# One-hots of the edge loops made by ScalarE from broadcast rows, and one TensorE tile instead of two in odd groups

## The chip, the cores and the metric

One core of a Trainium2 chip runs the whole program in one launch. The metric is the device time of that launch in microseconds; the median of three runs is given, and beside it the time of the execution that was profiled.

## The reference

A graph neural network of four layers on 3125 nodes with 64 features. The graph has 103125 edges (50000 pairs in both directions and a loop on every node), sorted by destination. After each layer the result is added to the input and normalised (`_layernorm`). The two layers that the change touches run over the edges:

```python
# layer 0
x = jnp.concatenate([h[src], h[dst], e], axis=1)
m = jax.nn.relu(x @ W1 + b1) @ W2 + b2
h_new = jax.ops.segment_sum(m, dst, num_segments=h.shape[0])
# layer 1
msg = jax.nn.relu(x[src] + edge_attr @ We + be)
aggr = jax.ops.segment_sum(msg, dst, num_segments=x.shape[0])
```

Layer 1 then has a small perceptron on the nodes. Layers 2 and 3 are 3 and 10 propagations of the form `segment_sum(norm * x[row], col)`; the kernel does them as products with a dense matrix of edge weights, which it builds during the two edge loops and stores in HBM.

## The kernel before

Edges are taken in 101 superblocks of 1024, eight tiles of 128 edges each. Since W1 is linear, layer 0 multiplies nodes first: each edge needs a row P[src] of one product, a row Q[dst] of another and its own weight times one row of W1. Layer 1 needs a row of the node table and a product of the edge's 32 attributes. `edge_loop` (L410) runs the superblocks of a layer on every engine, with buffers 0 and 1 in turn: even superblocks (b = 0) and odd ones (b = 1), "groups" below. Each engine has a list of instructions of its own, in the order written in its `superblock` function, and semaphores join them.

The rows of the source nodes are fetched in two ways. `TILES` (L74) says which of the eight tiles TensorE takes: tiles 6 and 7, in even and in odd groups. The other six are GpSimd's: six indirect DMAs (L645) that read 128 rows each by the indices in `idx`, once the sums of the superblock two before are done (they free the buffer G) and the indices have landed. TensorE takes a tile by multiplication with a one-hot: the source number is split into a high and a low part; the code of the low part (0 to 639) is broadcast over the partitions by SP (L495, 128 x 256), VectorE compares it with the five slices of 128 (`source_one_hot`, L808, 128 x 1280 for two tiles, into SOH), TensorE multiplies by the node table (`gather`, L1413: five slices times three parts of the table, so 15 matmuls of 128 x 320 a tile), and VectorE keeps the one of five blocks that the high part names (`select`, L815) and adds it into place (L819).

Per superblock the engines do, in this order:

- SP: indices (L500) once the add of the superblock two before is done, the code of the next one (L495); in layer 0 it reads a base from memory and loads two half tiles of Q rows into QD (L508), in layer 1 the attributes (L512); then three loads of records for the dense matrix (L520), each behind a base read from memory (L517).
- VectorE: the low half of a piece of the dense matrix (`pair_low`, L830 to L832), the add of fetched and multiplied rows (L858), one-hots of the destinations (L798, over 47 columns, and the weight beside them, L802), the outer half of the dense piece (L839 to L846), `select` of the next superblock, the sum into the node aggregate (L869), and `source_one_hot` of the superblock after that.
- ScalarE: ReLU (L1228), in layer 0 `product_copy` (L1223), and two copies of the dense piece (L1237, L1238).
- TensorE: in layer 0 four transposes (L1389) that turn the destinations' one-hots into OHT (copied out of PSUM by `product_copy`), sums over the destinations (L1425, eight matmuls), products of the next superblock (L1400 with OHT and QD in layer 0, L1404 in layer 1), the dense piece (L1436, twelve), `gather` of the superblock after that.

Layer 0's loop runs from about 36 to 1180 us, layer 1's from about 1220 to 2258 us, the dense products after that.

## Time and profile before

| | |
|---|---|
| median of 3 runs | 3354.52 us (3352.54 to 3356.98) |
| the profiled execution | 3358.99 us |
| its span, mean granted clock of TensorE | 3357.2 us, 0.937 |
| busy: PE, PEld, DVE, ACT, POOL | 84%, 55%, 53%, 12%, 35% |
| the chain that ended last, by engine | PE 46%, unknown queue 23%, issue 12%, DVE 11% |
| costliest lines (busy us) | L1589 (dense products) 896.6; L1413 896.7; L645 574.7 and 573.2 |

PE is TensorE, PEld its loads of weights, DVE is VectorE, ACT ScalarE, POOL GpSimd; SPq is the queue of SP's instructions. In a row of the timeline stand the start, the length, the engine, the line of the kernel, the instruction with its output and inputs and how many were grouped; in brackets how long the engine had been idle and what released it. "remote" is a releaser that the profile can't name, "issue" is time in which nothing that the profile shows was waited for. A share of busy time is a mean over the span: the two edge loops and the dense stage have to be read apart.

### The profile page before, as it was taken

To read this page: it belongs to the slowest core of one execution; us is meant where nothing else is said; L and a number is where in the kernel's file an instruction comes from. 1 tells how busy PE (TensorE), PEld (TensorE's weight loads), DVE (VectorE), ACT (ScalarE), POOL (GpSimd) and SP (SyncE) were. 2 spreads that over 40 slices of the span, in tenths; PEclk is the share of its full clock that TensorE was granted. 3 is DMA by queue.
4 is the path that set the end of the run, shared out by engine and by line. 5 is a ranking of instruction groups with operands and counts; after the bars stand their busy time and mean duration, and the time that the engine had idled before them with its cause. 6 is when DMAs were issued, how large, how long until landed. Compare 5 with 4: busy or idle time off the path is not lost.

```text
span 3357.2 us, 59891 instructions
## 1 busy us (share of the span) xinstructions
PE 2806.0 (84%) x18663; PEld 1849.7 (55%) x18663; DVE 1773.6 (53%) x3579; ACT 390.8 (12%) x835; POOL 1161.3 (35%) x1229
## 2 busy tenths in 40 slices
PE   6788888888888858777877778874996999999997
PEld 4676766776766746666666666663332333333332
DVE  4566666666666647766777667764843111111112
ACT  2111111111111111111111111111000000000000
POOL 4454545554554525555555555540000000000000
PEclk9888989989889969999999999995998999999999
DMA  4122222222112222222222222221996998989896
GB/s 103 28 47 45 46 46 46 46 45 46 41 39 46 45 50 59 59 58 58 60 59 59 59 59 60 59 53 51 360 349 238 346 350 315 353 315 351 307 353 229
DMA packets 405485, 448.17 MB, mean 133 GB/s; under 512 B 183567, under 2 KB 222581, under 8 KB 402154
## 3 DMA queue, kind: packets, MB, share of 16 engines
q1 hardware_dynamic: 352698, 377.18, 35.1%
q0 software_dynamic: 38784, 39.79, 6.3%
q10 hardware_dynamic: 13920, 30.00, 2.4%
q8 instruction: 63, 1.03, 0.1%
q14 instruction: 20, 0.16, 0.0%
HBM read 416.44 MB, written 30.36 MB: 133 GB/s over the span
## 4 chain that ended last, share of the span: by engine, by line
PE 46%; another core or an unknown queue 23%; issue 12%; DVE 11%; DVEq 3%; ACT 2%; DMA 2%; ACTq 0%; SPq 0%
PE bank L1589 25%; PE bank L1413 8%; PE bank L1436 4%; PE bank L1400 2%; DVE arena L858 2%; PE bank L1425 2%; PE bank L1564 2%; DVEq L851 1%; PE bank L1593 1%; DVE arena L798 1%; DVE arena L808 1%; DVE bank L815 1%; DVE arena L832 1%; DVE arena L819 1%
## 5 line engine op out<-in xcount | busy, mean ns | idle before, releaser
L1589 PE MATMUL bank<-arena 128*64 128x512 f32 (+1 forms) x4368 | 896.6, 546 | 81.4 <-DVE arena L1060 33.3
L1413 PE MATMUL bank<-arena 128*128 128x320 bf16 x6090 | 896.7, 304 | 78.4 <-DVE arena L808 44.1
L1413 PEld LDWEIGHTS bank<-arena 128*128 128x128 bf16 x6090 | 598.5, 100 | 347.7 <-DVE arena L808 53.2
L645 POOL DMA_INDIRECT arena<-d_p,arena x606 | 574.7, 948 | 581.0 <-DMA arena<-in_src 216.9
L645 POOL DMA_INDIRECT arena<-d_t,arena x606 | 573.2, 946 | 505.3 <-issue 223.7
L1589 PEld LDWEIGHTS bank<-arena 128*64 128x64 f32 x4368 | 315.8, 136 | 572.1 <-issue 491.5
L815 DVE SCALAR_TENSOR_TENSOR bank<-arena,bank 128x320 f32<-128x320 f32 x404 | 210.4, 553 | 698.0 <-remote 554.2
L1425 PE MATMUL bank<-arena 128*65 128x47 f32 x3232 | 276.0, 233 | 213.0 <-issue 197.8
L1436 PE MATMUL bank<-arena 128*128 128x150 f32 x2352 | 392.6, 323 | 1.3 <-issue 1.2
L1436 PEld LDWEIGHTS bank<-arena 128*128 128x128 f32 x2352 | 376.5, 219 | 8.6 <-issue 3.0
L1425 PEld LDWEIGHTS bank<-arena 128*65 128x65 f32 x3232 | 243.6, 139 | 247.0 <-issue 223.0
L1105 DVE TENSOR_TENSOR arena<-bank,arena 128x256 f32<-128x256 f32 (+1 forms) x70 | 27.8, 398 | 631.9 <-PE bank L1564 631.9
L808 DVE TENSOR_TENSOR arena<-arena,bank 128x1280 bf16<-128x1280 f32 x203 | 299.4, 1475 | 0.0
L846 DVE TENSOR_TENSOR arena<-arena,bank 128x900 f32<-128x900 f32 x196 | 214.4, 1094 | 6.8
L1237 ACT ACTIVATE arena<-bank 128x144 f32 x192 | 55.9, 291 | 1220.0 <-issue 534.6
L1400 PE MATMUL bank<-arena 96*128 96x128 f32 x808 | 145.2, 335 | 54.2 <-ACT arena L1223 48.5
L831 DVE TENSOR_TENSOR arena<-arena,bank 128x768 f32<-128x768 f32 x196 | 184.8, 943 | 0.0
L819 DVE TENSOR_REDUCE arena<-bank 128x64 f32<-128x320 f32 x404 | 178.5, 484 | 0.0
L1400 PEld LDWEIGHTS bank<-arena 96*128 96x128 f32 x808 | 123.2, 233 | 68.8 <-issue 67.3
L1228 ACT ACTIVATE arena<-arena 128x512 f32<-128x512 f32 x202 | 129.6, 642 | 266.2 <-issue 156.0
L1404 PE MATMUL bank<-arena 128*128 128x256 f32 x404 | 120.2, 409 | 43.2 <-DMA arena<-in_edge_attr 24.8
L1326 ACT ACTIVATE arena<-bank 128x512 f32<-128x512 f32 x78 | 46.8, 600 | 900.6 <-PE bank L1593 900.6
(190 smaller groups left out, 1582.6 us busy)
## 6 DMA issues: line engine op xcount, KB each, us to landing
arena<-d_w SPq DMA_DIRECT2D x312, 1024.0 KB, 8.8
arena<-d_code SPq DMA_DIRECT2D x203, 128.0 KB
d_w<-arena ACTq DMA_DIRECT2D x24, 1024.0 KB
arena<-in_edge_attr SPq DMA_DIRECT2D x101, 128.0 KB
arena<-d_p,arena POOLq DMA_INDIRECT x606
arena<-d_t,arena POOLq DMA_INDIRECT x606
arena<-d_rec SPq DMA_DIRECT2D x588, 4.0 KB
arena<-in_src SPq DMA_DIRECT2D x202, 4.0 KB
```

The costliest lines, as they stand in the source:

```text
L645: g.indirect_dma_start(G[:, b, j, 0:F], None, table, bass.IndirectOffsetOnAxis(ap=idx[:, b, j:j + 1], axis=0)).then_inc(r.g[b], 16)
L808: d.tensor_tensor(SOH[:, 0:n], codes[:, b, GT - n:GT].unsqueeze(2).to_broadcast([P, n, SLICES, P]), qtab.unsqueeze(1).unsqueeze(3).to_broa ...
L815: d.scalar_tensor_tensor(psY[z], iota[:, 0:SLICES].unsqueeze(2).to_broadcast([P, SLICES, F]), hiS[:, tile - 8 + GT, ds(i, 1)], psY[z], ALU ...
L819: d.tensor_reduce(G[:, b, tile, 0:F], psY[z].rearrange("p r f -> p f r"), AX, ALU.add).then_inc(r.sel, 1)
L831: d.tensor_tensor(alo[:, b], bc(0, P), iotaP.unsqueeze(1).to_broadcast([P, PT, P]), ALU.is_equal).then_inc(s.pair_step, 1)
L846: d.tensor_tensor(outer[:, b].rearrange("p t (c j) -> p t c j", j=WIN), hi1.unsqueeze(3).to_broadcast([P, PT, NB, WIN]), dsel.unsqueeze(2) ...
L1228: a.activation(rows_, rows_, ACT.Relu).then_inc(r.relu[b], 1)
L1400: last = t.matmul(psPre[:, P * j:P * j + P], OHT[:, b, P * j:P * j + P], QD[:, b, :], start=True, stop=True)
L1413: last = t.matmul(psY[g], SOH[:, g, a_, :], X[:, a_, z, :, :], start=a_ == z == 0, stop=a_ == SLICES - 1 and z == PARTS - 1)
L1425: last = t.matmul(psSeg[0:F + 1, 64 * b:64 * b + SPAN], G[:, b, j, 0:F + 1], OH[:, b, j, 0:SPAN], start=j == 0, stop=j == 7)
L1436: last = t.matmul(prod[:, :, STEP * w:STEP * w + WIN], alo[:, b, TPW * w + j, :], outer[:, b, TPW * w + j, :].rearrange("p (c j) -> p c j" ...
L1589: last = t.matmul(banks[t_ % 4][F * (n % 2):F * (n % 2) + F, 0:w_], old[:, n, :], right, start=n < 2, stop=False)
```

## The change

1. `TILES` becomes ((6, 7), (7,)): in odd groups TensorE fetches one tile and GpSimd seven.
2. `source_one_hot` goes from VectorE to ScalarE. It takes |code - q| by five activations (Abs with a pointer as bias, one for each slice, 128 x 256 in even groups and 128 x 128 in odd), then 1 - 2|..| through one Relu over all slices (1280 or 640 columns). It stands behind the ReLU of the superblock and waits for the code and for the matmuls of the next superblock, which read the one buffer.
3. In layer 0 the transposes and `product_copy` go. SP broadcasts the destinations of four tiles over 48 partitions, twice, and loads the two rows of weights below them, from arrays that the host lays out; ScalarE makes the one-hots out of these rows in place (`one_hot_rows`: Abs and Relu, 96 x 512), ahead of the ReLU. QD has 48 rows a half. VectorE no longer copies the weight beside the one-hots of layer 0.
4. TensorE's gather waits for the one-hots (six signals a superblock) and, new, for the selection of the superblock before. The weights by edge are prepared in the unsorted path alone, which these inputs don't take.

```diff
-TILES = ((6, 7), (6, 7))
+TILES = ((6, 7), (7,))
...
             def load_code(r, i, b):
-                sp.wait_ge(r.soh, i)
+                sp.wait_ge(r.soh, (SLICES + 1) * (i - 1) + 1)
...
                     for half in range(2):
-                        sp.dma_start(QD[(SPAN + 1) * half:(SPAN + 1) * half + SPAN, b, F * half:F * half + F],
-                                     d_q[ds(base, SPAN), :]).then_inc(r.qd[b], 16)
+                        sp.dma_start(OHT[ROWS * half:ROWS * half + ROWS, b, :].bitcast(i32),
+                                     dst_rows[ds(i, 1), half, :].to_broadcast([ROWS, 4 * P])).then_inc(r.row[b], 16)
+                    sp.dma_start(OHT[2 * ROWS:KROW, b, :], ew1_rows[ds(i, 1), :, :].rearrange("o z e -> (o z) e")).then_inc(r.row[b], 16)
+                    for half in range(2):
+                        sp.dma_start(QD[ROWS * half:ROWS * half + ROWS, b, F * half:F * half + F],
+                                     d_q[ds(base, ROWS), :]).then_inc(r.qd[b], 16)
...
+            def one_hot_rows(r, i, h, b):
+
+                act.wait_ge(r.row[b], 48 * (h + 1))
+                spot = OHT[0:2 * ROWS, b, :]
+                a.activation(spot, spot.bitcast(i32), ACT.Abs, bias=biasT[:, ds(i, 1)]).then_inc(r.oht[b], 1)
+                act.wait_ge(r.oht[b], 2 * h + 1)
+                a.activation(spot, spot, ACT.Relu, bias=ones[0:2 * ROWS, :], scale=-2.0).then_inc(r.oht[b], 1)
+
+            def source_one_hot(r, i, h, b, before):
+
+                n = len(TILES[b])
+                act.wait_ge(r.code[b], 16 * (h + 1))
+                if before is not None:
+                    act.wait_ge(r.y, before)
+                for a_ in range(SLICES):
+                    a.activation(SOH[:, 0:n, a_, :], codes[:, b, GT - n:GT, :], ACT.Abs, bias=minusq[:, a_:a_ + 1]).then_inc(r.soh, 1)
+                act.wait_ge(r.soh, (SLICES + 1) * i + SLICES + 1)
+                a.activation(SOH[:, 0:n], SOH[:, 0:n], ACT.Relu, bias=ones, scale=-2.0).then_inc(r.soh, 1)
...
             def superblock(r, i, h, b, k, kh, q, mb, qh, more):
+                hn, bn = following(h, b)
+                if more and r is R[0]:
+                    one_hot_rows(r, i + 1, hn, bn)
                 act.wait_ge(r.add[b], h + 1 + 1)
                 rows_ = G[:, b, :, 0:F]
                 a.activation(rows_, rows_, ACT.Relu).then_inc(r.relu[b], 1)
-                hn, bn = following(h, b)
-                if more and r is R[0]:
-                    product_copy(r, hn, bn)
+                if exists(r, i + 2):
+                    source_one_hot(r, i + 2, h + 1, b, fetched(hn, bn) + len(TILES[bn]))
...
-            def gather(r, i, b):
-
-                pe.wait_ge(r.soh, i + 1 + 1)
+            def gather(r, i, b, before):
+
+                pe.wait_ge(r.soh, (SLICES + 1) * (i + 1) + 1)
+                if before is not None:
+                    pe.wait_ge(r.sel, 2 * before)
```

How the instructions move, at three places of layer 0's loop. A row is the line in the kernel's file, the instruction, and its output and inputs with their shape; ISA and REGISTER_ALU are waits and address arithmetic. The file of the change has other line numbers.

ScalarE, an even superblock, before, from the ReLU (L1228) over `product_copy` (L1223) to the copies of the dense piece:

```order
L1228 ACTIVATE arena<-arena 128x8x64
L1222 REGISTER_ALU
L1223 ACTIVATE arena<-bank 96x512
L1233 REGISTER_ALU
L1236 ISA
L1237 ISA
L1237 ACTIVATE arena<-bank 128x9x16
L1238 ISA
L1238 ACTIVATE arena<-bank 128x16x16
```

and now, from the two passes over the rows (L1220, L1222) over the ReLU (L1241) to the one-hots of the source (L1231, L1233):

```order
L1220 ACTIVATE arena<-arena 96x512
L1221 REGISTER_ALU
L1222 ACTIVATE arena<-arena 96x512
L1239 REGISTER_ALU
L1241 ACTIVATE arena<-arena 128x8x64
L1227 REGISTER_ALU
L1229 ISA
L1231 ACTIVATE arena<-arena 128x2x128 x5
L1232 ISA
L1233 ACTIVATE arena<-arena 128x1280
```

One copy is gone, and eight activations have come, two ahead of the ReLU and six behind it; the copies of the dense piece now come after these.

TensorE, an odd superblock, before, from the transposes (L1389) over the sums (L1425), products (L1400) and dense piece (L1436) to the gather (L1413):

```order
L1389 MATMUL bank<-arena 96x128 x4
L1425 MATMUL bank<-arena 65x47 x8
L1395 REGISTER_ALU
L1398 REGISTER_ALU
L1400 MATMUL bank<-arena 128x128 x4
L1436 MATMUL bank<-arena 128x25x6 x6
L1409 REGISTER_ALU
L1413 MATMUL bank<-arena 128x320 x30
```

and now (sums L1434, products L1410, dense piece L1445, gather L1425):

```order
L1434 MATMUL bank<-arena 65x47 x8
L1405 REGISTER_ALU
L1407 REGISTER_ALU
L1408 REGISTER_ALU
L1410 MATMUL bank<-arena 128x128 x4
L1445 MATMUL bank<-arena 128x25x6 x6
L1419 ISA
L1421 ISA
L1425 MATMUL bank<-arena 128x320 x15
```

The transposes are gone, and the gather has 15 matmuls in place of 30; one more wait stands ahead of it.

SP, one superblock, before, from the code (L495) over the base to the Q rows (L508):

```order
L495 ISA
L495 DMA arena<-d_code 128x256
L504 ISA
L504 TENSOR_LOAD arena
L504 ISA x2
L508 ISA
L508 DMA arena<-d_q 47x64 x2
```

and now (code L498, base L507, destination rows L511, weights L513, Q rows L515):

```order
L498 ISA
L498 DMA arena<-d_code 128x256
L507 ISA
L507 TENSOR_LOAD arena
L507 ISA x2
L511 DMA arena<-in_dst_rows 48x512
L511 ISA
L511 DMA arena<-in_dst_rows 48x512
L513 DMA arena<-in_ew_rows 2x512
L515 ISA
L515 DMA arena<-d_q 48x64 x2
```

Three transfers have come between the base and the Q rows; the record loads and the next indices follow behind.

## Rows read from the trace of the kernel before

**Rows 1.** Busy time by stretch: us, PE, PEld, DVE, ACT, POOL busy, PEclk, DMA share, GB/s.
```profile
100.00:1100.00 1000.00, 845.11 (x6262) 695.90 (x6261) 637.71 (x1344) 158.91 (x356) 509.30 (x539) 0.90 0.20 44
1300.00:2200.00 900.00, 720.12 (x5465) 567.29 (x5465) 623.79 (x1323) 108.17 (x266) 500.85 (x530) 0.99 0.26 59
...
2600.00:3000.00 400.00, 386.01 (x2078) 146.50 (x2080) 60.10 (x152) 19.94 (x37) 0.00 (x0) 0.98 0.95 333
```

**Rows 2.** Timeline of GpSimd in layer 1: start, length, instruction, idle time before it.
```profile
1503.56 0.95 POOL L645 DMA_INDIRECT arena<-d_t,arena  x1 [2.50 <-issue]
...
1509.81 0.94 POOL L645 DMA_INDIRECT arena<-d_t,arena  x1 [0.30 <-issue]
1513.31 0.95 POOL L645 DMA_INDIRECT arena<-d_t,arena  x1 [2.55 <-PE bank L1425]
```

**Rows 3.** Timeline of layer 1 beside them, all engines.
```profile
1505.72 4.32 PE L1413 MATMUL bank<-arena 128*128 128x320 bf16 x30 [1.02 <-DVE arena L808]
...
1512.41 1.01 DVE L815 SCALAR_TENSOR_TENSOR bank<-arena,bank 128x320 f32<-128x320 f32 x2 [2.98 <-remote]
...
1515.28 0.29 ACT L1237 ACTIVATE arena<-bank 128x144 f32 x1 [7.17 <-issue]
1515.47 0.39 ACT L1238 ACTIVATE arena<-bank 128x256 f32 x1
...
1515.77 0.45 PE L1413 MATMUL bank<-arena 128*128 128x320 bf16 x2 [0.73 <-issue]
```

**Rows 4.** The longest waits of VectorE and GpSimd, 60 to 2258 us.
```profile
DVE bank L815 <- remote: 549.5, 174, 8.1
...
POOL arena L645 <- DMA arena<-in_src: 381.6, 78, 46.9
...
POOL arena L645 <- PE bank L1425: 282.6, 82, 14.2
```

**Rows 5.** Timeline of GpSimd in layer 0.
```profile
708.02 0.94 POOL L645 DMA_INDIRECT arena<-d_p,arena  x1 [0.30 <-issue]
712.75 0.95 POOL L645 DMA_INDIRECT arena<-d_p,arena  x1 [3.79 <-DMA arena<-in_src]
```

**Rows 6.** Timeline of SP's transfers in layer 0.
```profile
703.14 7.26 SPq L520 DMA_DIRECT2D arena<-d_rec  x3
710.45 0.33 SPq L500 DMA_DIRECT2D arena<-in_src  x1
...
714.07 7.26 SPq L520 DMA_DIRECT2D arena<-d_rec  x3
```

**Rows 7.** Timeline of layer 0 beside them, all engines.
```profile
708.98 0.24 PE L1425 MATMUL bank<-arena 128*65 128x47 f32 x1 [0.54 <-issue]
...
710.44 0.84 PE L1425 MATMUL bank<-arena 128*65 128x47 f32 x11 [0.48 <-issue]
...
710.64 1.01 DVE L815 SCALAR_TENSOR_TENSOR bank<-arena,bank 128x320 f32<-128x320 f32 x2 [3.96 <-remote]
...
716.39 0.64 ACT L1228 ACTIVATE arena<-arena 128x512 f32<-128x512 f32 x1
```

**Rows 8.** ScalarE's groups by shape: busy us, mean ns, idle time before.
```profile
L1228 ACT ACTIVATE arena<-arena 128x512 f32<-128x512 f32 x202 | 129.6, 642 | 266.2 <-issue 156.0 <-DVE arena L858 104.8 <-ACT arena L1238 4.9
...
L1188 ACT ACTIVATE arena<-arena 128x1600 bf16<-128x1600 f32 x6 | 9.2, 1536 | 12.2 <-DVE arena L986 4.6 <-DVE arena L791 3.8 <-DVE arena L789 3.7
L1307 ACT ACTIVATE arena<-bank,arena 64x512 f32<-64x512 f32 x6 | 4.1, 684 | 24.4 <-PE bank L1540 24.4
L1185 ACT ACTIVATE arena<-bank 128x512 f32<-128x512 f32 x6 | 3.5, 596 | 5.0 <-PE bank L1371 5.0
```

**Rows 9.** Timeline at the end of layer 1: fetches and selections.
```profile
2242.08 0.55 DVE L815 SCALAR_TENSOR_TENSOR bank<-arena,bank 128x320 f32<-128x320 f32 x1
...
2242.66 0.95 POOL L645 DMA_INDIRECT arena<-d_t,arena  x1 [0.30 <-issue]
...
2245.12 0.56 DVE L815 SCALAR_TENSOR_TENSOR bank<-arena,bank 128x320 f32<-128x320 f32 x1 [2.48 <-remote]
```

More of the change, by code:

```diff
@@ L186, in build @@
         lo_row = at(o_lorow, NWIN, parts=1).bitcast(i32)
+        biasT = at(take(NSB), NSB, parts=2 * ROWS)
+        place = at(take(2), 2, parts=2 * ROWS)
         t = [o_wres]
@@ L379, in layer_signals @@
                 r.qd = two("qd0")
-                r.tr = two("tr0")
-                r.trc = two("trc0")
+                r.row = two("row0")
+                r.oht = two("oht0")
             else:
@@ L940, in general0 @@
             def general0():
+                v.wait_ge(s.ew_c, 2)
                 records()
@@ L1166, in _ @@
             a = nc.scalar
-            start_rings(act, [s.pair_e, [s.gen_out]])
+            start_rings(act, [s.pair_e, [s.gen_out], [r.soh for r in R]])
             act.dma_start(dstN, dst.rearrange("(p e) -> p e", e=SBE)).then_inc(s.ld_dst, 16)
@@ L1175, in _ @@
                 for half in range(2):
-                    row = (SPAN + 1) * half + SPAN
+                    row = 2 * ROWS + half
                     act.dma_start(QD[row:row + 1, b, F * half:F * half + F], W1_0[2 * F:2 * F + 1, :]).then_inc(s.ld_wtsq, 16)
@@ L1195, in _ @@
             store_q(0, 16)
-            act.wait_ge(s.bc_t, B_EW)
-            for half in range(2):
-                a.activation(ewall.rearrange("p i k -> p k i")[:, 4 * half:4 * half + 4, :],
-                             banks[2 + half][:, 0:4 * NSB].rearrange("p (k i) -> p k i", i=NSB), ACT.Copy).then_inc(s.ew_c, 1)
             act.wait_ge(s.bc_t, B_HI)
@@ L1288, in general0 @@
             def general0():
+                act.wait_ge(s.bc_t, B_EW)
+                for half in range(2):
+                    a.activation(ewall.rearrange("p i k -> p k i")[:, 4 * half:4 * half + 4, :],
+                                 banks[2 + half][:, 0:4 * NSB].rearrange("p (k i) -> p k i", i=NSB), ACT.Copy).then_inc(s.ew_c, 1)
                 act.wait_ge(s.st_p, 32)
@@ L1383, in _ @@
             pe.wait_ge(s.ld_wtsq, WTSQ)
-            def transposes(r, h, b):
-                hp, bp = (h, 1) if b == 0 else (h + 1, 0)
-                pe.wait_ge(r.oh[b], 2 * h + 2)
-                for j in range(4):
-                    last = t.transpose(psT[0:2 * (SPAN + 1), P * j:P * j + P],
-                                       OH[:, b, 2 * j:2 * j + 2, :].rearrange("p k c -> p (k c)"), ident)
-                last.then_inc(r.tr[b], 1)
             def products(r, h, b):
@@ L1417, in superblock @@
                 hn, bn = following(h, b)
-                if more and r is R[0]:
-                    pe.wait_ge(r.trc[b], h + 1)
-                    transposes(r, hn, bn)
                 pe.wait_ge(r.relu[b], h + 1)
-                pe.wait_ge(r.oh[b], 2 * h + 2)
+                pe.wait_ge(r.oh[b], (1 if r is R[0] else 2) * (h + 1))
                 pe.wait_ge(r.agg[b], h + 1)
@@ L1462, in ordered @@
             def ordered(layer):
-                if layer == 0:
-                    transposes(R[layer], 0, 0)
                 products(R[layer], 0, 0)
                 pe.wait_ge(s.tab, 5 * layer + 5)
-                gather(R[layer], 0, 0)
-                gather(R[layer], 1, 1)
+                gather(R[layer], 0, 0, None)
+                gather(R[layer], 1, 1, len(TILES[0]))
                 edge_loop(pe, layer, superblock, None, None if layer else after)
@@ L1644 @@
     args.append(nc.dram_tensor("in_x_T", (F, NP), mybir.dt.float32, kind="ExternalInput").ap())
+    for name, rows, kind in (("dst_rows", "in_dst", mybir.dt.int32), ("ew1_rows", "in_edge_weight1", mybir.dt.float32)):
+        arrays[f"in_{name}"] = np.ascontiguousarray(arrays[rows][:EP].reshape(NSB, P, 4, 2).transpose(0, 3, 2, 1).reshape(NSB, 2, 4 * P))
+        args.append(nc.dram_tensor(f"in_{name}", (NSB, 2, 4 * P), kind, kind="ExternalInput").ap())
     args.append(nc.dram_tensor("out_0", (N, F), mybir.dt.float32, kind="ExternalOutput").ap())
```

75 lines of the change are left out of this document (36 added, 39 removed).

## The prediction

> **What bounds the kernel now.** I read the busy time by stretch first, to see which part of the span the change can reach. Nothing after about 2300 us is edited: there TensorE is busy 386.01 of 400 us and the DMA engines .95 of the time, loading the dense factors [rows 1]. What is left are the two edge loops of 101 superblocks each. GpSimd issued 539 indirect fetches in 1000 us of layer 0 and 530 in 900 us of layer 1 [rows 1]; at six a superblock that is 89.8 and 88.3 superblocks, so a superblock takes **11.13 us in layer 0 and 10.19 us in layer 1**. No engine is full: TensorE .85 and .80, VectorE .64 and .69, GpSimd .51 and .56, ScalarE .16 and .12 [rows 1]. So the bound is a ring, and the question is which.
>
> The timeline of one piece of layer 1 shows it. GpSimd's six fetches of a group come one after another, 0.95 us each with 0.30 us between, 7.2 us from first start to last end, and then it pauses [rows 2]: 1510.75 to 1513.31 here, on the average 10.19 − 7.2 = 3.0 us; in layer 0, 11.13 − 7.2 = 3.9 us. Beside the batch that begins at 1503.56, TensorE begins its own 30 matmuls (two tiles) at 1505.72, recorded as done at 1510.04. Yet VectorE, which had been idle for 2.98 us, starts on their result only at 1512.41, 1.66 us after the last fetch [rows 3]. Layer 0 is the same: last fetch done at 708.96, selection at 710.64 [rows 5, 7]. The reason stands in TensorE's and SP's rows. TensorE does the sums over destinations that follow at full pace up to a point, and then one matmul at a time (0.24 us of work behind 0.54 of idleness), "issue" named as the releaser (708.98 is one of two such), until 710.44, about 1.5 us behind the last fetch, where the other 11 go in one run [rows 7]. SP's three loads of records take 7.26 us [rows 6], where other issues of SP take 0.33 each. So while fetches are being issued these two engines get their instructions slowly, and what TensorE owes the others shows up when the batch is over. The table of waits agrees: VectorE waits 549.5 us at the selection (L815) for something the profile can't name; GpSimd waits 381.6 us for the loaded indices and 282.6 us for the sums of TensorE (L1425) [rows 4]. **The ring that sets the period is: a batch of fetches, its tail of 1.4 to 1.7 us, then the sums' signal or SP's next index load, then the next batch.** In layer 0 the last link is SP: it issues the load at 710.45 straight behind its last record load (703.14 + 7.26), and GpSimd starts 2.30 us later [rows 5, 6].
>
> **The change part by part.** *GpSimd gets a seventh fetch in odd groups.* That is one more start-to-start step, 1.25 us [rows 2], on the ring in each of about 50 odd groups a layer. Taken whole it is 0.63 us a superblock, 63 us a layer.
>
> *TensorE loses 15 of 30 matmuls in odd groups* (half of 4.32 us [rows 3]) *and four transposes per superblock of layer 0.* Both run beside a batch that ends later than they do, so their own time is worth nothing. What they can be worth is room: with fewer instructions ahead, the sums fall into the part that TensorE runs at full pace, and their signal comes before the batch's end. In layer 1 the pause of 3.0 us behind an odd batch could then shrink. At best it falls by the whole 1.25 us, because SP's index load, which is about as late as the sums, is paced by its own instructions and gains the longer batch; at worst by nothing, because the result seen by VectorE has so far come 1.5 to 1.7 us behind the batch whatever lay before it. I take the middle, 0.6 us. Layer 1: odd groups +1.25 − 0.6 = +0.65 us, even groups 0, so 0.32 us a superblock, **+33 us**.
>
> *SP gets three more loads in layer 0* (two of destination rows, one of weights), ahead of the record loads. An issue costs 0.33 us where SP is not slowed [rows 6], so the record loads begin 1.0 us later, and the instructions around them make it about 1.2. In an even group the batch would start at 712.75 and end at 719.96 as before; the slow time ends about 1.4 us behind it, at 721.4. Of the 7.26 us of record loads, begun at 715.2, 6.2 are done then, and the rest goes at the unslowed pace (some 0.4 us): SP reaches the index load at about 721.8 instead of 721.33, **+0.45 us**. In an odd group the batch, and with it the slow time, lasts 1.25 us longer, past 722.5, where the record loads are now through: **+1.2 us**. The two are not added to the 1.25 of the fetch; they replace it, because here SP and not the batch is the last link. Mean 0.83 us, 101 times: **+83 us**. Bounds: 0 extra from SP leaves 63 us or, with the pause shrinking, about 0; SP's 1.0 us whole in every group on top of the fetch gives (0.63 + 1.0) × 101 = +164 us.
>
> *The one-hots go from VectorE to ScalarE.* VectorE's are the last of a chain of 3.36 us from the selection's start (1512.41) to the next matmuls (1515.77) [rows 3]. ScalarE's cost has no row of its own. Two copies in SBUF of 512 and 1600 elements, 642 and 1536 ns, give 0.82 ns an element; a pointer as bias adds 0.09 us (684 against 596 ns at 512 elements) [rows 8]; and a following instruction starts 0.10 us before the end of the one ahead (1515.28 + 0.29 against 1515.47) [rows 3]. So by estimate five passes over 256 elements at 0.42 and one over 1280 at 1.36, with a signal between them, are 3.65 us, and in odd groups five at 0.32 and one of 640 at 0.84 are 2.5 us. They start when TensorE's result is seen, as the selection did; the next matmuls begin 0.3 us later in even groups and 0.85 us sooner in odd. Either way they are recorded as done before the batch beside them ends (now with 0.7 us to spare, 1510.04 against 1510.76 [rows 2, 3]): nothing, and if that cover fails +0.3 in even groups, 15 us a layer. The Trainium skill ("ScalarE: Activation LUTs", section What ACT_TABLE_LOAD costs) puts an activation with a pointer as bias at 280 ns + 0.833 ns an element and the overlap of two at 93 ns; worked out from that, an estimate, the even set takes 3.4 us. No row here shows such an instruction on 256 elements, and the sum stays the same by either. Its section Rules for kernel authors says to use VectorE and not ScalarE for such simple operations, which speaks against this part; here VectorE is idle for 2.98 us at the selection with the work and would be longer without it [rows 3], and so I give it no price.
>
> *The rows' one-hots of layer 0* are two passes of 512 elements on ScalarE (by the same estimate 0.73 us each), in the place of one copy of 0.59 us. They stand ahead of the ReLU and need SP's rows: issued at about 712.3 to 713.3, landing some 2.3 us later like the index load, done by about 717, against a ReLU at 716.39 to 717.03 [rows 7]; the sums that need it stand behind the matmuls of the fetch, which end some 3 us later. Nothing. On VectorE the copy beside the one-hots goes; it is inside a wait. The preparation gains and loses single instructions: nothing, ±5 us.
>
> **The sum:** 83 + 33 = 116 us more. The profiled execution took 3358.99 us (span 3357.2), 4.5 us over the median of the runs; from the median, 3354.5 + 116 = **3470 us**.
>
> **The rivals.** *The hold is on the whole batch (slower still).* If signals always wait for the batch's end and SP's loads come on top, layer 1 gets 63 us and layer 0 164 us: 3354.5 + 227 = 3582. For it: the tail of 1.5 to 1.7 us stands behind every batch looked at. Against it: SP ran its record loads in the same 7.26 us twice [rows 6], which is a count and not a batch's end.
>
> *TensorE comes free (faster).* What decides is whether 15 matmuls and the sums fit into what TensorE runs at full pace; in layer 0 it ran 30, four transposes and a few of the 16 sums before it slowed (11 were left at 710.44 [rows 7]). If they do, the odd pause in layer 1 falls from 3.0 to about 1.05 us (2.3 from index load to batch, less the 1.25 that the batch is longer) and the even one to 2.3: a pair takes 7.2 + 8.45 + 3.35 = 19.0 us in place of 20.4, −0.7 a superblock, −70 us. In layer 0, with transposes gone and SP not last, pauses of 3.0 and 1.75 give 20.4 for 22.26, −0.93, −94 us. Together 3354.5 − 164 = 3190; half of that with one layer alone, about 3270. For it: near the end of layer 1 a first tile's result was taken up at 2242.08 while the batch still ran to 2243.61 [rows 9], so a result need not wait for it. Against it: the second tile's was taken up at 2245.12, 1.51 us behind the batch, and SP gets more work, not less.
>
> *The shifts cancel.* The shrinking pause pays for the seventh fetch in both layers and SP's loads are covered: 3355.
>
> **How the numbers follow.** A measurement of this kernel can tell about 0.2%, 7 us, from no change. Forecast 0.48 (by its own bounds +63 with nothing from SP and the odd pause shrinking in layer 1, to +184 with 1.2 us in every group of layer 0 and 63 us in layer 1: 3418 to 3539), whole hold 0.18, TensorE free 0.28, cancelled 0.06. The first two are slower, 0.66; 0.29 for faster takes in a part of the cancelled case; 0.05 within. The range leaves out the far end of the faster case and of the whole hold, a tenth each: 3230 to 3590.
>
> **What would show it.** In the profile after: GpSimd's odd batches of seven at the same 0.95 us and 0.30 between; selection still starting about 1.6 us behind them in even groups; layer 0 at about 12.0 us a superblock with GpSimd's pauses named for the indices, layer 1 at about 10.5; SP's index load behind the record loads; ScalarE's share up to .4 to .5 and no one waiting for it last. Wrong if VectorE's wait at the selection falls to a small part in odd groups and GpSimd's batches follow each other within 2 us (faster), if a wait for SP's rows appears on ScalarE ahead of the ReLU, or if the dense stage moves.

## The result, and the profile after

The changed kernel takes 3531.11 us (median of 8 runs, 3525.64 to 3534.12), the kernel before 3353.53 in the same measurement: a ratio of **1.0526, 95% interval 1.0514 to 1.0537**, 178 us slower. 3470 us had been forecast, in a range of 3230 to 3590. The profiled execution has a span of 3531.7 us.

The stages, from the first and last start of GpSimd's fetches (the view of one line's instructions):

| us | before | after | difference |
|---|---|---|---|
| up to the first fetch | 35.0 | 32.4 | −3 |
| layer 0, first to last fetch | 1138.8 | 1285.8 | +147 |
| between | 47.8 | 41.6 | −6 |
| layer 1, first to last fetch | 1030.6 | 1095.5 | +65 |
| behind the last fetch | 1105.0 | 1076.4 | −29 |

So the edge loops lost 212 us and 37 came back, most of them in the dense stage, which the change doesn't edit. Busy time by stretch of the kernel after, with the columns of [rows 1]:

```profile
100.00:1100.00 1000.00, 708.55 (x4602) 600.09 (x4602) 416.96 (x951) 423.20 (x867) 481.77 (x511) 0.80 0.24 56
1400.00:2200.00 800.00, 615.62 (x4005) 460.77 (x4006) 393.63 (x957) 296.58 (x663) 450.85 (x478) 0.83 0.25 57
```

At 6.5 fetches a superblock on the average these are 12.7 and 10.9 us a superblock, where 12.0 and 10.5 were expected. VectorE fell to .42 and .49, ScalarE rose to .42 and .37; TensorE's granted clock fell from .90 and .99 to .80 and .83. A pair of superblocks of layer 1 after, from the timeline of all engines:

```profile
1602.68 2.11 ACT L1231 ACTIVATE arena<-arena 128x256 bf16<-128x256 f32 x5 [6.54 <-remote]
...
1603.55 0.94 POOL L654 DMA_INDIRECT arena<-d_t,arena  x1 [2.55 <-issue]
...
1604.82 1.36 ACT L1233 ACTIVATE arena<-arena 128x1280 bf16<-128x1280 bf16 x1
...
1606.33 5.59 PE L1425 MATMUL bank<-arena 128*128 128x320 bf16 x30 [1.13 <-issue]
...
1609.78 0.94 POOL L654 DMA_INDIRECT arena<-d_t,arena  x1 [0.30 <-issue]
...
1612.25 1.02 DVE L823 SCALAR_TENSOR_TENSOR bank<-arena,bank 128x320 f32<-128x320 f32 x2 [3.80 <-PE bank L1425]
1612.31 1.57 ACT L1231 ACTIVATE arena<-arena 128x128 bf16<-128x128 f32 x5 [5.14 <-PE bank L1425]
...
1613.59 0.94 POOL L654 DMA_INDIRECT arena<-d_t,arena  x1 [2.86 <-issue]
...
1615.17 2.24 PE L1425 MATMUL bank<-arena 128*128 128x320 bf16 x15
...
1617.97 1.11 PE L1434 MATMUL bank<-arena 128*65 128x47 f32 x16 [0.57 <-issue]
...
1621.07 0.94 POOL L654 DMA_INDIRECT arena<-d_t,arena  x1 [0.31 <-issue]
...
1623.87 0.56 DVE L823 SCALAR_TENSOR_TENSOR bank<-arena,bank 128x320 f32<-128x320 f32 x1 [4.86 <-remote]
...
1624.62 0.94 POOL L654 DMA_INDIRECT arena<-d_t,arena  x1 [2.60 <-remote]
```

The odd batch (1613.59 to 1622.01) is 1.25 us longer than the even one (1603.55 to 1610.72). TensorE was through early beside it: 15 matmuls recorded as done at 1617.41, all 16 sums at 1619.08, at full pace, three microseconds ahead of the batch's end. Yet VectorE takes the result up at 1623.87, 1.86 us behind the batch, and the next batch starts 2.61 us behind it. Beside the even batch it is the other way round: the 30 matmuls begun at 1606.33 are recorded as done at 1611.92, 1.20 us behind the batch's last fetch.

One pair of batches is a sample. These are means over layer 1 (superblocks 4 to 98, worked out from the fetches and matmuls of the two traces), by the kind of batch; [rows 2] shows the pause behind an odd one:

| layer 1, mean us | pause behind odd batches | pause behind even ones | the 30 matmuls beside the even batch | their recorded end |
|---|---|---|---|---|
| before | 3.38 | 2.60 | 4.32 | 1.24 ahead of the batch's end |
| after | 2.73 | 3.30 | 6.00 | 1.35 behind it |

The pause behind odd batches shrank by 0.65 us, the one behind even batches grew by 0.70. With the fetch a pair of superblocks is 1.25 − 0.65 + 0.70 = 1.30 us longer, 65 us in 50 pairs.

SP's transfers in layer 0 after (timeline of SP), which answer to [rows 6]:

```profile
710.26 0.33 SPq L503 DMA_DIRECT2D arena<-in_src  x1
710.87 0.33 SPq L498 DMA_DIRECT2D arena<-d_code  x1
712.02 0.85 SPq L511 DMA_DIRECT2D arena<-in_dst_rows  x2
712.97 0.28 SPq L513 DMA_DIRECT2D arena<-in_ew_rows  x1
713.44 2.08 SPq L515 DMA_DIRECT2D arena<-d_q  x2
716.78 6.14 SPq L527 DMA_DIRECT2D arena<-d_rec  x3
723.59 0.34 SPq L503 DMA_DIRECT2D arena<-in_src  x1
```

From one index load to the next are 13.3 us here; the record loads begin 6.5 us behind the index load, where it was 3.6 before (710.45 to 714.07 [rows 6]). The mean pause behind even batches of layer 0 grew from 2.99 to 4.83 us; the one behind odd batches stayed as it was (4.90 and 5.00), with the batch 1.25 us longer. All engines beside these transfers:

```profile
711.16 2.31 PE L1425 MATMUL bank<-arena 128*128 128x320 bf16 x15
...
712.56 0.94 POOL L654 DMA_INDIRECT arena<-d_p,arena  x1 [4.98 <-DMA arena<-in_src]
...
715.15 0.55 DVE L823 SCALAR_TENSOR_TENSOR bank<-arena,bank 128x320 f32<-128x320 f32 x1
```

Here VectorE takes TensorE's result up at 715.15, 2.6 us into a batch (712.56 to 720.98). In layer 0 of this kernel 128 of 143 selections begin inside a batch, of the kernel before 14 of 190: a result of TensorE need not wait for the batch's end. The table of waits after, which answers to [rows 4]:

```profile
POOL arena L654 <- DMA arena<-in_src: 560.4, 112, 40.6
...
DVE bank L823 <- remote: 422.9, 90, 12.3
...
ACT arena L1220 <- DMA arena<-in_ew_rows: 347.0, 94, 7.0
```

GpSimd waits 179 us more for indices than before, and there is the new wait that the prediction had named as a sign of being wrong: ScalarE waits 347 us for SP's rows ahead of the ReLU. It looks like the main cost of layer 0; an experiment below says that it is not.

### The profile page after: what moved, and what is told of

The parts are those of the page before. It is cut to its first block, busy times and chain, and to the rows that moved or that the text cites. A ratio compares the mean times of both kernels' runs of the same rounds, so it can differ in the third digit from the quotient of the medians.

```text
span 3531.7 us, 57984 instructions
## 1 busy us (share of the span) xinstructions
PE 2751.2 (78%) x16736; PEld 1799.0 (51%) x16736; DVE 1413.0 (40%) x3077; ACT 1039.9 (29%) x2152; POOL 1252.8 (35%) x1330
## 4 chain that ended last, share of the span: by engine, by line
PE 51%; issue 18%; SPq 17%; another core or an unknown queue 4%; ACT 3%; DVE 3%; DMA 1%; ACTq 0%; POOL 0%; DVEq 0%; POOLq 0%
PE bank L1599 24%; PE bank L1425 11%; PE bank L1445 6%; SPq L524 5%; SPq L527 4%; PE bank L1434 3%; PE bank L1414 2%; SPq L515 2%; SPq L511 2%; PE bank L1574 1%; ACT arena L1231 1%; SPq L507 1%; PE bank L1603 1%; SPq L498 1%
## 5 line engine op out<-in xcount | busy, mean ns | idle before, releaser
L1425 PE MATMUL bank<-arena 128*128 128x320 bf16 x4575 | 768.0, 329 | 114.4 <-issue 75.0
L1425 PEld LDWEIGHTS bank<-arena 128*128 128x128 bf16 x4575 | 484.5, 107 | 374.2 <-issue 119.7
L1445 PE MATMUL bank<-arena 128*128 128x150 f32 x2352 | 490.3, 366 | 142.3 <-issue 142.0
L1231 ACT ACTIVATE arena<-arena 128x256 bf16<-128x256 f32 (+1 forms) x1015 | 371.7, 442 | 647.0 <-remote 397.0
L1434 PE MATMUL bank<-arena 128*65 128x47 f32 x3232 | 274.7, 259 | 361.6 <-issue 218.0
L1445 PEld LDWEIGHTS bank<-arena 128*128 128x128 f32 x2352 | 452.5, 254 | 177.2 <-issue 173.3
L1434 PEld LDWEIGHTS bank<-arena 128*65 128x65 f32 x3232 | 255.6, 163 | 413.2 <-issue 260.5
L823 DVE SCALAR_TENSOR_TENSOR bank<-arena,bank 128x320 f32<-128x320 f32 x304 | 161.3, 552 | 544.2 <-remote 426.9
L1233 ACT ACTIVATE arena<-arena 128x1280 bf16<-128x1280 bf16 x203 | 222.7, 1097 | 6.6
L1410 PE MATMUL bank<-arena 98*128 98x128 f32 x808 | 184.0, 397 | 20.6 <-issue 20.5
L1220 ACT ACTIVATE arena<-arena 96x512 f32<-96x512 int32 x101 | 73.0, 722 | 356.9 <-DMA arena<-in_ew_rows 347.0
L1410 PEld LDWEIGHTS bank<-arena 98*128 98x128 f32 x808 | 160.6, 293 | 22.2 <-issue 22.1
```

The costliest lines, as they stand in the source:

```text
L823: d.scalar_tensor_tensor(psY[z], iota[:, 0:SLICES].unsqueeze(2).to_broadcast([P, SLICES, F]), hiS[:, tile - 8 + GT, ds(i, 1)], psY[z], ALU ...
L1231: a.activation(SOH[:, 0:n, a_, :], codes[:, b, GT - n:GT, :], ACT.Abs, bias=minusq[:, a_:a_ + 1]).then_inc(r.soh, 1)
L1233: a.activation(SOH[:, 0:n], SOH[:, 0:n], ACT.Relu, bias=ones, scale=-2.0).then_inc(r.soh, 1)
L1410: last = t.matmul(psPre[:, P * j:P * j + P], OHT[:, b, P * j:P * j + P], QD[:, b, :], start=True, stop=True)
L1425: last = t.matmul(psY[g], SOH[:, g, a_, :], X[:, a_, z, :, :], start=a_ == z == 0, stop=a_ == SLICES - 1 and z == PARTS - 1)
L1434: last = t.matmul(psSeg[0:F + 1, 64 * b:64 * b + SPAN], G[:, b, j, 0:F + 1], OH[:, b, j, 0:SPAN], start=j == 0, stop=j == 7)
```

## The experiments

The expectations name theories. Theory 1 is the prediction's: a fetch more on GpSimd's ring and three loads more on SP's are what costs. Theory 2: the rows cost through their landing, because ScalarE waits for them ahead of the ReLU. Theory 3: ScalarE's one-hots of the source are what costs. Theory 4: TensorE's lower clock is.

Twelve kernels ran, on three chips. The kernel before took 3294 us beside the first four, 3358 beside the next four, 3296 beside the next three (the first chip again) and 3298 beside the last, so ratios are compared and not times, and stages only between runs of the same chip. "Layer 0", "layer 1" and "tail" are from the first to the last fetch, and behind it, in the one profiled execution of each run; it lies up to 7.5 us off the run's median, so differences of a few microseconds between stages tell nothing.

| run | layer 0 | layer 1 | tail | ratio to before (95%) |
|---|---|---|---|---|
| first chip: only_tiles | 1141.3 | 1049.5 | 1099.0 | 1.0252 (1.0230 to 1.0274) |
| only_scalar | 1132.5 | 1017.2 | 1076.1 | 1.0017 (1.0006 to 1.0028) |
| only_rows | 1200.2 | 1008.7 | 1076.0 | 1.0212 (1.0192 to 1.0232) |
| no_rows | 1163.1 | 1079.4 | 1104.9 | 1.0412 (1.0391 to 1.0432) |
| three_loads | 1197.3 | 1002.2 | 1102.7 | 1.0294 (1.0278 to 1.0310) |
| relu_first | 1273.0 | 1079.3 | 1074.0 | 1.0643 (1.0611 to 1.0676) |
| padded | 1109.3 | 1003.8 | 1076.3 | 0.9913 (0.9899 to 0.9926) |
| second chip: before_again | 1135.3 | 1033.3 | 1104.1 | 1.0001 (0.9991 to 1.0012) |
| two_tiles | 1234.3 | 1041.7 | 1076.0 | 1.0213 (1.0196 to 1.0230) |
| left_out | 1134.9 | 1015.9 | 1097.6 | 0.9899 (0.9883 to 0.9916) |
| idx_early | 1162.0 | 1034.7 | 1105.6 | 1.0081 (1.0064 to 1.0098) |
| third chip: codes_scalar | 1086.0 | 988.0 | 1076.3 | 0.9807 (0.9787 to 0.9826) |

The padded kernel's loops are those of the kernel before, instruction for instruction, and the 30 us by which it is faster are those of its tail (below), so its 1109.3 and 1003.8 us serve as the kernel before on the first chip.

**One part alone: the tiles** (only_tiles).

```diff
-TILES = ((6, 7), (6, 7))
+TILES = ((6, 7), (7,))
```

> The kernel before with one edit: TensorE fetches one tile in odd groups, GpSimd seven. Theory 1 (the ring of GpSimd's batch): one more fetch of 1.25 us in each of 50 odd groups a layer, partly taken back by the shorter work of TensorE: layer 1 longer by 33 to 63 us, layer 0 by 0 to 63, in all 33 to 126 us slower than before. Theory 2 (the loads of rows are what costs): within 20 us of before. Theory 3 (ScalarE's one-hots are what costs): also near before, or faster, since TensorE does half as much in odd groups (up to 2.2 us in 50 groups a layer).

Measured: 77 us slower; layer 0 +32, layer 1 +46. The tiles cost by themselves, as theory 1 has it, and with no ScalarE in play. Both layers are below the 63 us of the bare fetch: the pauses shrank (in layer 1 from 2.87 to 2.59 us behind odd batches and from 2.58 to 2.46 behind even ones, padded kernel against this one).

**One part alone: ScalarE's one-hots of the source** (only_scalar): the kernel before with the new `source_one_hot` and the waits of the gather.

> The kernel before with one edit: the one-hots of the source made by ScalarE instead of VectorE, two tiles in every group, transposes and their copy as before. Theory 1: 0 to 30 us slower (0.3 us a group if the cover fails). Theory 2: within 10 us of before. Theory 3: the matmuls of the fetch start 0.3 to 0.8 us later in every group and this is on the ring, 60 to 160 us slower.

Measured: 4 us slower. The stages show that this hides two things: layer 0 +23 and layer 1 +13 us, and a tail of 1076 us in place of some 1105. Theory 3 is too large, "nothing" too small, though this profiled execution is 7 us slower than the run's median and the two figures are that uncertain.

**One part alone: the rows** (only_rows): the changed kernel with the other two parts undone.

> The changed kernel with the other two parts undone: rows broadcast by SP and one-hots of them on ScalarE in layer 0, the one-hots of the source on VectorE, two tiles of TensorE in every group. Only layer 0 can change. Theory 1: SP's three more loads put its index load later by 0.45 to 1.0 us a superblock: 45 to 100 us slower than before. Theory 2: ScalarE waits for the landing of these rows ahead of the ReLU, and the sums of TensorE and the buffers wait for the ReLU: over 100 us slower by itself. Theory 3: within 50 us of before.

Measured: 67 us slower; layer 0 +91, layer 1 +5, the tail shorter again. That is inside theory 1's range; theory 2 asked for over 100, and 91 in the layer is too near to that to decide.

**Two parts: no rows** (no_rows): the kernel before with the new TILES and ScalarE's one-hots of the source.

> The kernel before with both other edits (ScalarE's one-hots of the source, one tile of TensorE in odd groups), but with transposes and their copy as before. Theory 1: layer 1 as in the changed kernel (some 67 us longer), layer 0 up to 63 us longer: 60 to 130 us slower than before. Theory 2: layer 0 as before, so 60 to 80 us slower. Theory 3: layer 0 longer by as much as layer 1, 100 to 150 us slower.

Measured: 133 us slower; layer 0 +54, layer 1 +76. Tiles and one-hots one by one make 32 + 23 = 55 and 46 + 13 = 59: they add up in layer 0, with 17 us more in layer 1. The total lies 3 us above theory 1's range and inside theory 3's. All three alone make 146 and 64, and the whole change had 147 and 65; in layer 1 the close agreement is chance, since two of the parts together already make 76.

The 17 us are in the pause behind even batches, worked out as above:

| layer 1, mean us | pause behind odd batches | pause behind even ones | start of the 30 matmuls behind the even batch's start | their length | their recorded end |
|---|---|---|---|---|---|
| padded | 2.87 | 2.58 | 2.09 | 4.32 | 0.77 ahead of the batch's end |
| only_tiles | 2.59 | 2.46 | 1.58 | 5.95 | 0.27 behind it |
| only_scalar | 3.11 | 2.58 | 2.14 | 4.32 | 0.73 ahead |
| no_rows | 2.49 | 3.18 | 2.70 | 5.84 | 1.29 behind |

With one tile in odd groups the 30 matmuls of the even ones run at a mean granted clock of .72 to .75 (1.00 in the padded kernel and in only_scalar) and take 1.5 to 1.6 us longer; with both edits they also begin later, end behind the batch, and the pause grows with them. Slow matmuls alone did not lengthen it. This is read from rows: no run changes the clock or the start by itself.

**The kernel before once more** (before_again, no edit).

> The kernel before itself, for a profile of its stages on the same chip as the others. Every theory: within 0.2% of before. From first to last fetch, layer 0 took 1138.8 us and layer 1 1030.6 in the first profile; the runs so far on this second chip (the layer 1 of the run with rows alone is the unchanged code and took 1008.7) let one expect some 20 us less in layer 1.

The second chip gives the stages of the first profile; the expected 20 us less belonged to the first chip.

**Two parts: two tiles in every group** (two_tiles).

```diff
-TILES = ((6, 7), (7,))
+TILES = ((6, 7), (6, 7))
```

> The changed kernel with two tiles of TensorE in odd groups as well: ScalarE's one-hots and the rows stay. If the parts add up, 4 + 67 = 71 us slower than before, all of it in layer 0. If ScalarE's one-hots cost only together with another part (they added 4 us alone, but 55 us on top of the one tile), layer 0 pays another 20 to 50 us here, as the ReLU now stands behind rows and the one-hots of the source behind the ReLU: 90 to 120 us slower. Layer 1 in either case as with ScalarE's one-hots alone (1017 us from first to last fetch).

Measured: 71 us slower, to the microsecond the sum of the parts. That is luck: by stages it is +99 in layer 0, +8 in layer 1 and −28 in the tail, where the parts make +114 and +18 and have each the shorter tail, which can be had only once. What the headline of the change (one-hots by ScalarE from rows) costs is 107 us of edge loops.

**No seventh fetch** (left_out): the rows of tile 6 of the odd groups are missing.

```diff
-TILES = ((6, 7), (6, 7))
+TILES = ((6, 7), (7,))
...
-                for j in range(TILES[b][0]):
+                for j in range(6):
...
-                v.wait_ge(r.g[b], 16 * TILES[b][0] * (h + 1))
+                v.wait_ge(r.g[b], 16 * 6 * (h + 1))
```

> The kernel before with one tile of TensorE in odd groups, and no seventh fetch: tile 6 of the odd groups is left out, so GpSimd issues six in every group. Theory 1 (the fetch on the ring costs): the cost of the one tile (77 us with seven fetches) goes, 0 to 40 us faster than before. Theory 4 (TensorE does less in odd groups and its granted clock falls, from .99 to .86 in layer 1, and the slower matmuls are what costs): still 40 us or more slower than before.

Measured: 34 us faster than before. Layer 1 is 17 us shorter and layer 0 the same, where the seventh fetch made them 46 and 32 us longer: 63 us between the two in layer 1, which is 50 odd groups times 1.25. So in layer 1 the fetch costs its whole 1.25 us, and TensorE's shorter work gives some 17 us back. Theory 4 falls as the cause of only_tiles' cost: the clock was down here too (.93 in layer 1 by the same stretch, .86 in only_tiles), and nothing got slower. A clock of .83, as in the changed kernel, this run doesn't have.

**Indices loaded earlier** (idx_early).

```diff
-                if r is R[1] or not isinstance(i, int) or i >= 2:
-                    sp.wait_ge(r.add[b], h + 1)
-                    sp.dma_start(idx[:, b, :], rows(src, i)).then_inc(r.idx[b], 16)
...
+                        if w == 0:
+                            load_idx(r, i + 1, *following(h, b))
```

> The kernel before with SP's load of the next superblock's indices moved ahead, behind the first of the three record loads and not behind the last. Theory 1 as the prediction put it (in layer 0 SP's index load is the last link of the ring): GpSimd's waits for the indices (381.6 us in the first profile) nearly vanish, the pause between batches in layer 0 falls from 3.9 us towards layer 1's 3.0: 50 to 110 us faster. Rival: the sums of TensorE arrive at nearly the same time as the indices, so the wait only changes its name: within 20 us of before.

Measured: 27 us slower, all in layer 0, and GpSimd's wait for indices is 560.8 us. Both expectations miss. The timeline of GpSimd and SP in layer 0:

```profile
702.28 0.33 SPq L495 DMA_DIRECT2D arena<-d_code  x1
...
704.45 1.48 SPq L510 DMA_DIRECT2D arena<-d_q  x2
...
707.88 0.94 POOL L652 DMA_INDIRECT arena<-d_p,arena  x1 [0.30 <-issue]
710.24 0.01 SPq L522 DMA_DIRECT2D arena<-d_rec  x1
710.45 0.36 SPq L500 DMA_DIRECT2D arena<-in_src  x1
...
711.66 1.51 SPq L522 DMA_DIRECT2D arena<-d_rec  x2
712.76 0.95 POOL L652 DMA_INDIRECT arena<-d_p,arena  x1 [3.94 <-DMA arena<-in_src]
```

Two record loads fewer stood ahead of the index load, and it was issued at the same place all the same, 1.6 us behind the last fetch (708.82), with the first record load right ahead of it; in the next turn it is 2.0 (719.97 and 721.96). SP didn't stand still in between: beside this batch it issued both Q rows (704.45 to 705.93) and worked out the address of the first record load. From 703.33 to 710.24 the trace has twelve instructions of SP, in steps of some 0.7 us; from 710.24 six start within 0.21 us. Over 300 to 1100 us of the kernel before, SP starts an instruction every 0.46 us from 2 us behind a batch's start to 1.3 us behind its end, and every 0.17 us in the rest. **A batch slows SP down; it doesn't hold it to the end**: in layer 1 of the kernel before, 44 of 94 index loads (superblocks 4 to 97) are issued inside a batch.

And SP has no slack in layer 0: between 300 and 1100 us the trace shows no wait of SP for a signal, in the kernel before, in the changed one and in this one. A turn of SP has the same instructions wherever the index load stands among them, so the move gives SP nothing back. Why it lost 27 us is not shown.

**Three loads that nobody reads** (three_loads): the kernel before, and in layer 0 in front of the Q rows

```diff
+                    for half in range(2):
+                        sp.dma_start(spare[48 * half:48 * half + 48, :].bitcast(i32),
+                                     dst_rows[ds(i, 1), half, 0:508].to_broadcast([48, 508])).then_inc(spare_in[b], 16)
+                    sp.dma_start(spare[96:98, :], ew1_rows[ds(i, 1), :, 0:508].rearrange("o z e -> (o z) e")).then_inc(spare_in[b], 16)
```

> The kernel before with SP's three loads of rows added in layer 0 where the change has them, into a place that nobody reads; transposes, their copy and all else as before. Theory 1 (SP's issues are what the rows cost): layer 0 longer by 45 to 100 us, most of the 93 that rows seem to cost there. Theory 2 (the ReLU stands behind the rows' landing on ScalarE): layer 0 longer by less than 30 us. The dense stage as before (1105 us behind the last fetch).

Measured: layer 0 +88 us, 0.87 us a superblock, and nothing in layer 1 (1002.2). The rows alone cost 91. So SP's loads are the price of the rows, nearly all of it; the 3 us between the two are less than single executions can tell. How late SP becomes shows in where its index loads of layer 0 stand: 33 of 94 are issued inside a batch in the padded kernel, none here.

**The ReLU ahead of the rows** (relu_first).

```diff
-                if more and r is R[0]:
-                    one_hot_rows(r, i + 1, hn, bn)
                 act.wait_ge(r.add[b], h + 1 + 1)
                 rows_ = G[:, b, :, 0:F]
                 a.activation(rows_, rows_, ACT.Relu).then_inc(r.relu[b], 1)
+                if more and r is R[0]:
+                    one_hot_rows(r, i + 1, hn, bn)
```

> The changed kernel with one piece moved on ScalarE: the ReLU of a superblock ahead of the one-hots of the next one's rows, and not behind. Theory 2: the sums of TensorE no longer wait for the rows' landing (347 us of waits on ScalarE in the changed kernel), layer 0 comes back by 50 to 100 us. Theory 1: SP is as late as it was, the wait only moves from the sums to the products: within 25 us of the changed kernel (ratio to before 1.045 to 1.055).

Measured: 206 us slower than before, more than the changed kernel (ratio 1.0643 against 1.0526) and above theory 1's range too. The timeline of layer 0 in this kernel:

```profile
712.68 0.64 ACT L1239 ACTIVATE arena<-arena 128x512 f32<-128x512 f32 x1 [3.37 <-DVE arena L866]
...
713.38 1.14 PE L1434 MATMUL bank<-arena 128*65 128x47 f32 x16 [2.44 <-ACT arena L1239]
...
716.51 0.72 ACT L1220 ACTIVATE arena<-arena 96x512 f32<-96x512 int32 x1 [3.19 <-DMA arena<-in_ew_rows]
...
718.12 2.07 PE L1410 MATMUL bank<-arena 98*128 98x128 f32 x8 [3.60 <-issue]
```

The ReLU and the sums are free now, and TensorE stands 3.6 us later, before the products that need the rows. Theory 2 falls: the 347 us on ScalarE were the shadow of SP's lateness and not a cost of their own.

**The dense stage** (padded).

```diff
-WARM = 12
+WARM = 24
```

> The kernel before with 24 in place of 12 warm-up transposes on TensorE at the start, which shifts the rest of its program by 24 instructions. In the profiles so far the time behind the last fetch is 1098 to 1106 us where the instruction queue carried 62 or 63 packets of 16 KB, and 1076 where it carried 34 to 36. If the place of TensorE's dense loop in its program decides whether its code is loaded in every turn, the shift (only 8 instructions more did it with ScalarE's one-hots alone) brings 35 packets and 1076 us: 29 us, 0.9%, faster than before. If it hangs on something else of those kernels, within 0.2% of before.

Measured: 30 us **faster** than before (0.9913), tail 1076.3. The instruction queue's line in the profile, first of the kernel before, then of the kernel after, then of this one (packets, MB, share):

```profile
q8 instruction: 63, 1.03, 0.1%
```

```profile
q8 instruction: 34, 0.56, 0.1%
```

```profile
q8 instruction: 36, 0.59, 0.1%
```

In the kernel before, 17 of these packets of 16 KB come between 2985 and 3355 us, inside the loop of the dense products, in a pattern that returns every 154 us; in the kernel after there is none from 2985 to 3435. All runs above with 62 or 63 packets have a tail of 1098 to 1106 us, all with 34 to 36 one of 1074 to 1076.

**Fewer loads on SP** (codes_scalar): the padded kernel, with the load of the codes, and of layer 1's attributes, issued by ScalarE two superblocks ahead.

```diff
-                if exists(r, i + 1):
-                    load_code(r, i + 1, 1 - b)
...
                 a.activation(rows_, rows_, ACT.Relu).then_inc(r.relu[b], 1)
+                if exists(r, i + 2):
+                    act.wait_ge(r.soh, i + 2)
+                    act.dma_start(codes[:, b, :, :].rearrange("p z e -> p (z e)"), d_code[ds(i + 2, 1), :].to_broadcast([P, GT * P])).then_inc(r.code[b], 16)
+                    if r is R[1]:
+                        act.wait_ge(r.pre[b], h + 1 + 1)
+                        act.dma_start(EAT[:, b, :], eattr[:, ds(256 * (i + 2), 256)]).then_inc(r.ea[b], 16)
```

> The kernel before with the 24 warm-up transposes and, besides, the load of the codes (both layers) and of the attributes (layer 1) issued by ScalarE behind its ReLU instead of by SP; the same bytes. Theory 1 in the other direction: three loads more on SP cost 88 us in layer 0, so one load less gives 20 to 40 us there, and layer 1, where GpSimd waits for indices too, 0 to 25 us: 50 to 90 us faster than before, 29 of it from the dense stage. Rival: what the three loads cost was their bytes or a full queue and not SP's instructions, or ScalarE's own issues (0.3 us each) now delay what waits for it: no faster than the padded kernel (29 us).

Measured: **65 us faster than before** (3233.54 against 3298.31 us, ratio 0.9807), 35 beyond the padded kernel. GpSimd's waits for the indices, in the padded kernel and here:

```profile
POOL arena L645 <- DMA arena<-in_src: 240.0, 46, 43.3
```

```profile
POOL arena L640 <- DMA arena<-in_src: 147.0, 21, 44.4
```

The opposite edit has the opposite sign and the size that was expected, with the same bytes, so it is not the bytes. Of the index loads of layer 0, 64 of 94 are issued inside a batch here. The loads also start earlier than before; no run separates that from SP's shorter turn. This kernel beats both.

## Why the prediction was right, and where it was not

Slower was right, and the two main mechanisms were (a fetch more on GpSimd's ring, three loads more on SP's): 212 us of loops, of which 116 had been put in the sum. In both layers the odd groups came out about as forecast, and the even groups did not. Step by step:

- **Layer 1, +33 forecast, +65 measured.** The odd groups were put at 1.25 − 0.6 us and measured 1.25 − 0.65. The reason given for the shrinking, SP's index load gaining on the longer batch, shows too: behind odd batches GpSimd waited for indices 31 times of 47 before and 8 times after. The size was the middle of a wide range, so it is in part luck. The step that failed is "even groups 0": their pause grew by 0.70 us. The sum had rested on the 30 matmuls being done before the batch beside them ends; they now end 1.35 us behind it, because they begin 0.93 us later than before (2.57 us behind the batch's start in place of 1.64) and take 6.00 us in place of 4.32 at a mean granted clock of .72. The prediction had one mean pause, 3.0 us, for both kinds of batch (3.38 and 2.60), and no term for the clock.
- **Layer 0, +83 forecast, +147 measured.** Here too the odd groups were near (+1.2 forecast, 1.25 + 0.10 measured) and the even ones far off (+0.45 forecast, +1.84 measured). "The two are not added to the 1.25 of the fetch; they replace it" fails as a sum: rows 91, tiles 32 and ScalarE's one-hots 23 add up to 146. What was mis-sized is SP's term. Three loads alone cost 0.87 us a superblock, close to three unslowed issues (1.0) and twice the 0.45: most of a later start was to vanish in the time in which SP is slow anyway, and since SP has no wait in layer 0 it was paid nearly whole. The split by kind is one of pauses and not of causes: the tile alone moves layer 0's pause from behind the odd batches to behind the even ones (4.54 to 2.71 and 2.78 to 3.99, padded kernel against only_tiles).
- **The one-hots on ScalarE, nothing forecast.** The estimate of their length was good: from 1602.68 to 1606.18 are 3.50 us in the even group (3.65), 1612.31 to 1614.74 are 2.43 in the odd (2.5). By the Trainium skill ("ScalarE: Activation LUTs", section What ACT_TABLE_LOAD costs) the even set came out at 3.4 us, an estimate; the trace agrees, with 495 ns for a pass over 256 elements and 1362 ns for the one over 1280. But the cover failed: alone they cost 13 us in layer 1, about the 15 that stood as the bound, and 23 in layer 0. Which link passes it on was not tried.
- **The dense stage, unchanged forecast, −29 measured.** "Nothing after about 2300 us is edited" was true of the source and not of the place of the code. Without it the time would have been about 3560.
- **The rivals.** The whole hold has nearly the loops' number (+227 by its sum, +212 measured) and not their reason: signals don't always wait for the batch's end (128 of 143 selections in layer 0 begin inside one), and SP's record loads do go on beside it, slowly, as the prediction had held against this rival. "TensorE comes free" falls for two reasons: in layer 1 TensorE is free three microseconds early beside the odd batch, and 45 of the 47 selections behind odd batches still start 1.5 to 2.0 us behind them; in layer 0 SP comes last. The errors, even groups at nearly nothing and a dense stage taken for fixed, partly cancelled in the total, which is luck.

## What to carry to other kernels

Where GpSimd issues a batch of indirect transfers in every turn of a ring, an engine that finishes early beside it gained little here: count what lies on the batch, and what SP has to issue behind it, and move issues to an engine with room before moving arithmetic. An idle engine that takes over work (ScalarE at .12) does not shorten a ring that did not wait for that work. Read a pause by the kind of turn, and not as one mean over turns that differ: here one kind shrank while the other grew. Compare stages that an edit doesn't touch as well: a shift of a few instructions moved the dense loop by 29 us, in either direction, and hid the cost of an edit that measured as +4.

## What the runs showed of the hardware

- Beside a batch of GpSimd's indirect fetches SP's instructions come slowly: one in 0.35 to 0.54 us in layer 0 of these kernels from 2 us behind the batch's start to 1.3 us behind its end, one in 0.17 us in the rest, with no wait of SP for a signal between 300 and 1100 us of the kernel before.
- Results of TensorE reach VectorE late in layer 1: the selection starts 1.5 to 2.0 us behind most batches, with 30 matmuls beside it or with 15, though the 15 are recorded as done 4.7 us ahead of the batch's end. In layer 0 of the changed kernel results raised early in a batch are taken up inside it.
- It is not the loading of code: from 300 to 1150 us of the kernel before, the queue table has no instruction packets at all. What slows SP and holds the results back stays open; no run here separates the candidates.
- A loop of TensorE can load its code in every turn, or not, by where it starts: 12 transposes more at the head of the program took 27 packets and 30 us away.
- TensorE's granted clock fell in the loops (.99 to .83 in layer 1). In the sample above it fell to the lower of its two levels (1.2 GHz) at 1602.2 and at 1622.7, each time behind an odd batch, beside which TensorE had 15 matmuls less to do; the 30 matmuls that follow took 5.59 us in place of 4.32 [rows 3]. The run that left out a tile had a lower clock than before as well (.93) and was faster, so a lower clock need not cost; at .83, with matmuls that end behind the batch, it may be part of what layer 1 lost, and how large a part is not shown.
- The same kernel took 3294 to 3358 us by chip, with the difference mostly in the edge loops.
